# Blank rows of a mixture-of-experts slot table: filled in advance by plain transfers, in place of eight late scatters

**Profiler page.** The page is one execution under the profiler, slowest core; times in us unless marked ns, Lnnn a source line. Parts: engine busy times, 40 slices in busy tenths (PEclk is TensorE's granted clock), DMA queues, the critical chain, the costliest instruction groups (busy, mean ns, idle before and its releaser), DMA issues. The chain is left out here.

```text
span 1666.7 us, 41779 instructions
## 1 busy us (share of the span) xinstructions
PE 1505.0 (90%) x14015; PEld 886.3 (53%) x14015; DVE 1141.2 (68%) x2465; ACT 858.8 (52%) x1733; POOL 844.9 (51%) x958
## 2 busy tenths in 40 slices
PE   6999999999999999957999999898997995999998
PEld 3575757575666656542444444343444653666645
DVE  6757475756566574737888888888868973666643
ACT  4434434353525353425777777776775431555532
POOL 1342525251524243346777777777735675344464
PEclk9999999999999999987999999999998998999999
DMA  6000000000000000012333333332401122433287
GB/s 233 1 2 1 1 0 0 0 0 0 0 0 0 0 0 0 1 45 81 85 107 92 108 89 90 103 98 79 109 12 29 60 89 92 123 117 114 78 142 171
DMA packets 57643, 97.98 MB, mean 59 GB/s; under 512 B 7904, under 2 KB 42720, under 8 KB 57536
## 3 DMA queue, kind: packets, MB, share of 16 engines
q1 hardware_dynamic: 41216, 69.10, 14.4%
q0 software_dynamic: 15312, 27.44, 6.4%
q10 hardware_dynamic: 1024, 0.26, 0.1%
HBM read 69.09 MB, written 27.56 MB: 58 GB/s over the span
## 5 line engine op out<-in xcount | busy, mean ns | idle before, releaser
L963 DVE TENSOR_REDUCE b_mx<-b_bank 128x2 f32<-128x512 f32 x512 | 338.7, 689 | 73.5 <-PE b_bank L1034 69.6
L933 ACT ACTIVATE b_pr<-b_bank 128x512 f32<-128x512 f32 x512 | 294.3, 596 | 115.5 <-PE b_bank L1049 110.7
L227 POOL TENSOR_TENSOR a_pr<-a_pr,a_sm 128x512 f32<-128x512 f32 x64 | 65.4, 1042 | 324.0 <-DVE a_sm L435 324.0
L1034 PE MATMUL b_bank<-b_kst,b_yst 32*128 32x256 f16 x1024 | 170.8, 278 | 62.3 <-DVE b_mx L963 21.9
L411 DVE TENSOR_TENSOR a_qcs<-a_bank,a_tabq 128x512 f32<-128x512 f32 x256 | 162.5, 681 | 85.9 <-PE a_bank L107 85.8
L1049 PE MATMUL b_bank<-b_yst,b_kst 32*128 32x256 f16 x1024 | 170.0, 276 | 0.0
L1063 PE MATMUL b_bank<-b_pr,b_vst 128*32 128x256 f32 x2048 | 165.2, 395 | 0.3 <-ACT b_num L919 0.3
L233 POOL TENSOR_TENSOR a_at<-a_a,a_at 128x512 f16<-128x512 f32 x128 | 146.6, 1166 | 35.4 <-ACT a_at L322 35.4
L105 PE MATMUL a_bank<-a_wh,a_at 128*128 128x256 f16 x512 | 140.1, 274 | 0.0
L106 PE MATMUL a_bank<-a_wl,a_at 128*128 128x256 f16 x512 | 139.6, 273 | 0.0
L107 PE MATMUL a_bank<-a_wh,a_at 128*128 128x256 f16 x512 | 139.6, 273 | 0.0
(11 more groups left out here) (210 smaller groups left out, 3725.9 us busy)
## 6 DMA issues: line engine op xcount, KB each, us to landing
b_c<-in_ctxS SPq DMA_DIRECT2D x32, 512.0 KB, 6.8
b_y<-y_rows SPq DMA_DIRECT2D x128, 96.0 KB
c_z<-z_slots SPq DMA_DIRECT2D x71, 132.0 KB
x_res<-y_parts POOLq DMA_DIRECT2D x16, 512.0 KB, 6.5
b_wst<-in_wC SPq DMA_DIRECT2D x14, 512.0 KB, 7.2
a_at<-in_wA SPq DMA_DIRECT2D x10, 512.0 KB, 8.3
x_res<-in_x SPq DMA_DIRECT2D x8, 512.0 KB, 9.3
y_rows<-b_y SPq DMA_DIRECT2D x32, 128.0 KB
```

Of the source, the lines that this page charges most:

```text
L933: nc.scalar.activation(pr[:, 4 * (t % 2) + ORDER[k], :], B[3 + TURN[t % 2][k]][:, :], ACT.Exp, scale=1.0 / (S_Y * S_C * float(np.sqrt(XD)) ...
L963: nc.vector.tensor_reduce(out=mx[:, t % 4, k::XJ].unsqueeze(2), in_=B[k % 2][:, :].rearrange("p (t l) -> p t l", t=2), axis=AX.X, op=ALU.m ...
L1034: ins = nc.tensor.matmul(B[k % 2][:, q * Q:(q + 1) * Q], yst[rows, r, h, q * P:(q + 1) * P], kst[rows, r, h * Q:(h + 1) * Q], start=True, ...
```

**Timings so far.**

| | us |
|---|---|
| runs of before | 1674.17, 1677.34, 1680.17 |
| median | 1677.34 |
| the profiled execution's own time | 1668.53 |
| its span in the profile | 1666.7 |
| TensorE matmuls busy | 1505.0 (90% of the span) |
| VectorE / ScalarE / GpSimd busy | 1141.2 / 858.8 / 844.9 |
| eight blank scatters, busy on GpSimd | 8 at 0.96 each |
| DMA read / written in device memory | 69.09 MB / 27.56 MB |

**Task.**

```python
x = x + self_attention(layernorm(x))
x = x + cross_attention(layernorm(x), ctx)      # 8 heads, context as keys and values
z = layernorm(x)
probs = softmax(z @ router.T)
top_v, top_i = top_k(probs, 2);  combine = one_hot(top_i) * (top_v / sum(top_v))
for e in range(8):
    gate, up = split(z @ gate_up[e].T)          # 176 + 176 columns
    out += (silu(gate) * up @ down[e].T) * combine[:, e]
x = x + out + sigmoid(z @ shared_gate.T) * shared_expert(z)
```

**Patch.** At the end of its work in self-attention, SyncE issues eight plain transfers that write the blank row tile from device memory over every region of `z_slots` (33 tiles for each of seven experts, 34 for the last, which takes the closing tile along). GpSimd waits for these before its first scatter of a token row in the third block. The eight blank scatters are removed, with the index tables `ends` and `endsu` that VectorE made for them, the copy of the blank tile in SBUF and the small transfers at the third block's start that filled that copy and the closing tile. The counts that other engines wait for are lowered to match.

```diff
 def block_a(...):       # SyncE, behind its loads
+            tiles = z_dram.rearrange("(n p) q -> n p q", p=P)
+            blank = a["pad"].unsqueeze(0)
+            for e in range(E):
+                n = RT + (e == E - 1)
+                sp.dma_start(tiles[RT * e:RT * e + n], blank.to_broadcast([n, P, ZW])).then_inc(stored, 16)
...
 def block_c(...):       # SyncE
-            sp.dma_start(pad[:, :], a["pad"]).then_inc(cst_in, 16)
-            sp.dma_start(z_dram[E * RT * P:(E * RT + 1) * P, :], a["pad"]).then_inc(cst_in, 16)
-
-            sp.wait_ge(tables, 2)
-            sp.wait_ge(z_sent, 16 * (2 * TILES + E))
+            sp.wait_ge(tables, 1)
+            sp.wait_ge(z_sent, 16 * 2 * TILES)
...
-            sp.wait_ge(stored, 16 * GROUPS)
+            sp.wait_ge(stored, 16 * (E + GROUPS))
...
                         # GpSimd
+            pool.wait_ge(stored, 16 * E)
...
-            for e in range(E):
-                nc.gpsimd.indirect_dma_start(z_dram, bass.IndirectOffsetOnAxis(ap=endsu[:, e:e + 1], axis=0), pad[:, :], None).then_inc(z_sent, 16)
-
-            pool.wait_ge(tables, 2)
...
                         # VectorE
-                    at = step(nc.vector.tensor_tensor(ends[:, :], B[3][:, GN // 2:GN // 2 + E], first[:, :], ALU.add))
...
-                if b == LAST_MARK:
-                    dve.wait_ge(disp, at)
-                    nc.vector.tensor_copy(endsu[:, :], ends[:, :]).then_inc(tables, 1)
...
                         # TensorE
-            pe.wait_ge(tables, 2)
+            pe.wait_ge(tables, 1)
```

More of the change, by code:

```diff
@@ L107, in matmul3, with block_a @@
     return nc.tensor.matmul(out, stat[1], mov[0], start=False, stop=stop)
-def block_a(nc, X, ident, a):
+def block_a(nc, X, ident, a, z_dram, stored):
     with ExitStack() as ctx:
@@ L1133, in _, with block_c @@
             transpose_output(PAIRS - 1)
-def block_c(nc, X, ident, WCh, WCl, a, out):
+def block_c(nc, X, ident, WCh, WCl, a, out, z_dram, stored):
     with ExitStack() as ctx:
@@ L1191, in block_c @@
         ei = sb("ei", [1, 2, NT], I32)
-        ends = sb("ends", [P, E])
-        endsu = sb("endsu", [P, E], U32)
         first = sb("first", [P, E])
         rows = sb("rows", [P, TILES])
-        pad = sb("pad", [P, ZW])
         dest = sb("dest", [P, 2, BT])
@@ L1208, in block_c @@
         B = [ctx.enter_context(nc.psum_tensor(f"c_bank{n}", [P, 512], F32)) for n in range(8)]
-        z_dram = nc.dram_tensor("z_slots", ((E * RT + 1) * P, ZW), F32, kind="Internal").ap()
         y_dram = nc.dram_tensor("y_parts", (2 * T + NT * P, D), F32, kind="Internal").ap()
@@ L1225, in block_c @@
         summed = [sem(f"summed{n}") for n in range(SUMS)]
-        stored = sem("stored")
         block = ctx.enter_context(nc.Block())
@@ L1233, in block_c @@
         LAST_MARK = len(MARKS) - 1
-        CONSTS, INIT = 16 * 11, 8
+        CONSTS, INIT = 16 * 9, 8
         BATCHES = -(-NT // BT)
@@ L1974, in build @@
         ident = ctx.enter_context(nc.sbuf_tensor("ident", [P, P], F32))
-        block_a(nc, X, ident, a)
+        z_dram = nc.dram_tensor("z_slots", ((E * RT + 1) * P, ZW), F32, kind="Internal").ap()
+        stored = ctx.enter_context(nc.semaphore("stored"))
+        block_a(nc, X, ident, a, z_dram, stored)
         if "B" in phases:
@@ L1980, in build @@
         if "C" in phases:
-            block_c(nc, X, ident, WCh, WCl, a, out)
+            block_c(nc, X, ident, WCh, WCl, a, out, z_dram, stored)
         else:
```

**After the run.** The edit saved 0.72% of the run time.

| | before | after |
|---|---|---|
| median, us | 1677.03 (14 runs, 1671.21 to 1685.6) | 1665.15 (14 runs, 1652.45 to 1676.67) |
| ratio of times, 95% interval | | 0.9928 [0.9908, 0.9947] |
| the profiled execution's own time, us | 1668.53 | 1652.45 |
| its span, us | 1666.7 | 1650.5 |

The kernel is faster by 11.9 us in the medians; the interval of the ratio, on 1677 us, is 8.9 to 15.4 us. The profiled pair lies further apart, 16.2 us in the spans, since the profiled execution of after was the fastest of its 14.

A forecast was written before the change was run, and what follows sets the result against it. The prediction took TensorE's wait before the first expert tile, ended by the scatters alone, as the bound. From 1677.3 us it took 10.1 for the scatters and 1 for the clock and added 1 for disturbance: 1667 us, range 1660 to 1676.

The forecast's parts named there:

- the distance between the last token scatter and the last blank one: End of GpSimd's scatter queue: without the eight blank scatters, loads, transposes and everything behind them move up by 10.1 us.
- a pause of about 4.5 us: TensorE before the first expert tile: it still waits about 4.5 us, so nothing else takes the gain.
- 1 us for a clock that a shorter pause might keep up: TensorE behind the wait: a shorter wait may raise the granted clock of 0.50, gaining 1 us of at most 3 us.
- 1 us of disturbance by the fill: Self-attention, while the blank tiles are written: an allowance of 1 us added to the time.
- The two wrong terms: The 1 us gained by a higher TensorE clock behind the wait and the 1 us lost to disturbance by the fill.
- the sum: Whole kernel: 1677.3 - 10.1 - 1 + 1, or 1667 us.
- The length of the fill: DMA during self-attention: about 36 MB in 150 us, or 300 us if reads count, ending far ahead of cross-attention.
- The feared loss: TensorE's self-attention loop: instruction fetches queued behind the fill stall it 15 to 20 us, time near 1683 us; slower 0.08.

**Why the prediction was right.**

The main cause of the measured outcome is that eight scatters of blank rows left the end of GpSimd's queue, where each delayed the first expert tile by its full spacing of 1.26 us. TensorE's pause there fell from 14.59 to 4.57 us, by 10.0 us, out of a measured gain of 11.9 us (8.9 to 15.4 us). With the eight scatters alone put back at that place, the time rose again by 10.2 us, by the ratios to before (0.9928 and 0.9989); with eight like them at the start of the third block instead, it did not (0.9923), and the pause was 4.50 us.

- The prediction priced the scatters by the distance between the last token scatter and the last blank one, 10.1 us, and left a pause of about 4.5 us. Measured: 10.0 us and 4.57 us. With the fill kept and the scatters put back, the time was that of before (1679.61 against 1679.97 us) and the pause 14.74 us; with sixteen at that place, the pause was 24.69 us. So the whole distance was on the path, and nothing else took the gain.
- It took 1 us for a clock that a shorter pause might keep up. That term was wrong, by its size: it is nothing. Behind the pause of 14.6 us, in the timeline of before, products of one size take 0.50 us where the granted clock is about 0.50, the lower of its two levels (1.2 GHz), and 0.31 us where it is 1.00, the higher (2.4 GHz):

```profile
1420.70 0.50 PE L107 MATMUL c_bank<-wc_hi,c_stl 128*128 x1
...
1421.75 0.31 PE L105 MATMUL c_bank<-wc_hi,c_sth 128*128 x1
```

  And after the pause of 4.6 us, in the timeline of after:

```profile
1405.22 0.50 PE L107 MATMUL c_bank<-wc_hi,c_stl 128*128 x1
...
1406.14 0.31 PE L105 MATMUL c_bank<-wc_hi,c_sth 128*128 x1
```

  From the first transpose the lower level held 6.4 us before (1415.38 to 1421.75) and 6.2 us after (1399.90 to 1406.14), and the expert tiles take 171.1 and 171.5 us. The idea behind the term is not excluded by this: where the fill was written twice, the pause came out at 3.74 us, the first four transposes behind it took 0.63 us in place of 1.08 us, the lower level showed only from 1419.50 to 1422.22 us, and the expert tiles took 170.1 us, about 1 us less, in one trace.
- It allowed 1 us of disturbance by the fill. That too is nothing: self-attention takes 709.4 us without the fill, 709.5 us with it, 709.4 us with it written twice. In the whole time the runs bound it less closely: the kernel with the fill and the eight scatters differs from before by -5.5 to +1.8 us. The two wrong terms were of opposite sign and equal size, so by luck the sum stood.
- The length of the fill was put at 150 us, by the opening's 243 GB/s, or 300 us if reads counted too. It took some 195 us, from 22 us to just under 220 us, because it did not run at one rate: seven of the eight transfers ran at some 300 GB/s, the last one at 55 GB/s for over 80 us. There was room to spare: the DMA engines of before move 0 to 2 GB/s from the second to the sixteenth of its 40 slices, and self-attention runs to 730 us.
- The feared loss, stalls of TensorE in self-attention on instruction fetches queued behind the fill, priced at 15 to 20 us from no row of the trace, did not come. The instruction queues of before and after carry the same 53 and 38 packets in the whole program, and the block's length is unchanged.
- The median fell 1.9 us further than the pause, and the traced pair 6.2 us further. Neither is shown to be an effect of the change: 10.0 us lies within the interval, and cross-attention, whose code is the same in all six traced kernels (before, after and four variants), took between 512 and 532 us in them, in no order that follows the edits. The traced execution of after had the shortest one, 512.3 us. Much of that spread goes with TensorE's clock: in the two shortest, before and after, TensorE is busy for 450 us of cross-attention at a mean granted clock of 0.96, in the three longest for 461 to 463 us at 0.93. The 14 executions of after show the same: the fastest, 1652.45 us, has a mean clock of 0.977, the slowest, 1676.67 us, one of 0.966. The 4.8 us between before and after are not of that kind, as busy time and clock agree there; their cause stays open.

**What to carry to other kernels.**

Work that does not depend on data belongs ahead of the queue whose end others wait for: here 36 MB written by idle DMA engines cost self-attention nothing (709.4 and 709.5 us), while 1 MB of scatters at the end of a queue cost 10 us. What such an operation is worth is its spacing in the queue (1.26 us), not its busy time (0.96 us), and only as far as the next releaser is behind it; the tables of tiles were ready some 20 us earlier, so all of it counted. Where executions of one kernel scatter by 10 us and more, divide the trace into blocks before giving a difference of two spans to a change.

**What the runs showed of the hardware that was not expected.**

The fill runs in two phases at steady shares: in a variant that writes every region a second time, to a spare place, 0.69 of the 16 DMA engines at 297 GB/s, then 0.13 at 55 GB/s. 11/16 is 0.69 and 2/16 is 0.13, so the seven copies of 33 tiles look like 11 engines and the last one of 34 tiles like 2, some 27 GB/s each (297/11 and 55/2); in the kernel after, the last eighth of the bytes takes over 80 of the 195 us. The shares are means over the 16 engines and do not show which of them worked. The Trainium skill, "DMA: Bandwidth & Descriptors", section "Why a DMA increments its semaphore by 16 and not by 1", has the rule: a copy uses the largest number of engines up to 16 that divides the size of the slowest dimension (other than 1) on both its sides, which is 11 for 33 and 2 for 34. The trace agrees with its 0.69 and 0.13; no run here tried another count of tiles.

A pause of TensorE of 4.6 us left as long a stretch at the lower clock behind it as one of 14.6 us (6.2 and 6.4 us from the first transpose on), and so did one of 24.7 us, with sixteen scatters (6.5 us). One of 3.7 us, with the fill written twice, did not: the granted clock was 0.88 in the first transposes, and the lower level showed for 2.7 us behind them.
